# Passes of the up and gate products put twelve beside each level in the third and fourth turn

## The chip, the cores and the metric

One core of a Trainium2 chip runs the whole program. The metric is the device time of one execution in microseconds (us). Several executions are made, and the median is taken.

## The reference, cut to what matters

A block of 1024 tokens with 256 channels goes through an RWKV-style attention, a layer norm, a gated feed-forward product with Hadamard rotations, and a second layer norm.

```python
def step(S, inputs):                       # over 1024 tokens, 4 heads of 64
    kv = k_t[..., :, None] * v_t[..., None, :]
    out_t = einsum('bhn,bhnm->bhm', r_t, u * kv + S)
    S = kv + w_t[..., :, None] * S
out = (out - mean) * rsqrt(var + EPS)      # by head
y = _layernorm(x + (out * gamma + beta) * g @ W_o.T)
x_up, x_gate = xh @ W_up.T * ..., xh @ W_gate.T * ...   # xh = fwht(y * SU_ug), INTER = 1024
z = silu(x_gate) * x_up
result = _layernorm(y + fwht(z * SU_dp) @ W_down.T * ...)
```

## The kernel before, in words

The tokens are taken in four groups of 256 (G = 4), and each group has a turn. In its turn a group's attention is computed, and beside it the feed-forward product of the group before: its eight up and gate products (`up_gate`, one for each 128 of the 1024 inner channels, it = 0 to 7). One more stretch behind the fourth turn does the feed-forward product of the last group. Every engine has its own list of instructions, written out by hand in `first_turn`, `turn` (the second turn) and `late_turn` (the third and fourth, g = 2 and 3). Nothing reorders it: an instruction that waits on a semaphore holds up all that stand behind it on its engine.

On PE (TensorE, from L1131) the part that matters is this. `level(g, n)`, n = 0 to 6, are sixteen small matmuls (L1285) that give one level of the attention matrix A. Each level but the first waits until DVE has scaled `rq` (L829, `q_scaled`) and POOL has scaled `kq` (L431, `k_scaled`) with the level before. So passes of `up_gate` (L1401) stand between the levels. One `up_gate(r, it)` is twelve passes: gate and up half, two chunks of channels, and three products of high and low parts. It writes a PSUM bank, `UG_BANK[it % 2]`, and waits for `h_ready` of the product two before.

Behind the levels come `k_transpose` (L1301), `chunk(g, 0)`, `chunk(g, 1)` and `norm_transpose` (L1335). A chunk is the attention's output for 128 tokens (L1314 and L1317, `o_psum`), and then the product for the state (L1326, `st_psum`), which at chunk 0 waits for `kT_ready`. Chunk 1 waits for `S_ready`, the state that DVE updates from chunk 0 (`state(g, 0)`, L861). `norm_transpose` waits for `norm_ready`, which is the end of a chain: ACT squares the output when both chunks are there (`square`, L631), DVE reduces it (`group_norm`, L890 and L893), POOL takes the power (`group_rsqrt`, L436), DVE multiplies (`group_norm_apply`, L898). Between chunks and transposes PE has passes of `up_gate` and steps of `down_whole`, the down product of group g - 2 (L1414), sixteen steps in all, each a 128x128 by 128x256 product that the profile shows as two records (x2).

On ACT, `silu(r, it)` (L659) reads the gate half of a product and waits for `ug_psum`. In the fourth turn only, `silus` lets `h_high` (L674) follow, a copy of the finished product that waits for DVE's `swiglu` of the same `it`; in the third turn the product is kept whole and `wd_high` (L668) follows the first four. `rectangles(g, 5)` and `(g, 6)` (L620) copy the two widest levels into A, and chunk 0 waits for both. `kT_out` (L626) copies the transposed k, and the state product of chunk 0 waits for it.

On DVE, `level(g, n, between)` scales `rq`, then does `between`, a `swiglu` (L979), then the masked copies into A (L845, for n below 5), then the product of the decays for the next level (L834). `swiglu` waits for `silu_ready`, and in the fourth turn for `h_low` on POOL (L459), which frees one of four buffers.

Of the kernel before, what the change touches and what calls it, by code (L numbers as in the profile page):

```python
# [42 lines left out]
IT = INTER // P  # L43
# [89 lines left out]
def build(nc, d):  # L133
    with ExitStack() as ctx:  # L134
# [212 lines left out]
        def of_level(n):  # L347
            return level_pair[n % 2][:].rearrange("p (e x) -> p e x", e=2)[:, :, 0:J * CH * HALF]
# [184 lines left out]
        def _(act):  # L533
# [77 lines left out]
            def rectangles(g, n):  # L611

                Ln = LEVELS[n]
                act.wait_ge(level_psum, 2 * (7 * g + n + 1))
                act.wait_ge(A_copied, MASKED * (g + 1))
                src = of_level(n).rearrange("p e (a b l) -> p e a b l", a=J * CH, l=Ln)
                dst = A[:].rearrange("p e a (b h l) -> p e a b h l", h=2, l=Ln)
                for b in range(Q // (2 * Ln)):
                    lo = 2 * Ln * b
                    last = nc.scalar.copy(dst[lo:lo + Ln, :, :, b, 1], src[lo:lo + Ln, :, :, b])  # L620
                last.then_inc(A_squares, 1)
# [34 lines left out]
            def silu(r, it):  # L656
                act.wait_ge(ug_psum, IT * r + it + 1)
                act.wait_ge(h_ready, IT * r + max(it - 1, 0))
                nc.scalar.activation(sg[:, it % 2], half(UG_BANK[it % 2], 1), ACT.Silu,  # L659
                                     scale=wsu[:, IT + it:IT + it + 1]).then_inc(silu_ready, 1)  # L660
# [9 lines left out]
            def h_high(r, it):  # L670
                act.wait_ge(h_ready, IT * r + it + 1)
                if it == 0 and r == G:
                    act.wait_ge(dn_psum, r)
                nc.scalar.copy(hs[0][:, it], h[:, it % HB]).then_inc(hh_ready, 1)  # L674

            def silus(r, first=0, end=IT):
                for it in range(first, end):
                    silu(r, it)
                    if it > first and r not in h_whole:
                        h_high(r, it - 1)  # L680
                if r not in h_whole:
                    h_high(r, end - 1)
# [53 lines left out]
            def late_turn(g):  # L736

                x_rotated(g)
                bonus_out(g)
                diagonal(g)  # L740
                if g == 2:
                    for it in range(4):
                        silus(g, it, it + 1)
                        wd_high(it)
                else:
                    silus(g, 0, 4)
                rectangles(g, 5)
                rectangles(g, 6)
                silus(g, 4, 5)
                kT_out(g)  # L750
                silus(g, 5, 7)
                square(g)
                silus(g, 7, IT)
                if g < G - 1:
                    r_out(g + 1)
                affine(g)
                if g < G - 1:
                    v_out(g + 1)
                    g_out(g + 1)
                y_signed(g + 1)  # L760
# [15 lines left out]
            for g in range(2, G):  # L776
                late_turn(g)
# [5 lines left out]
        def _(dve):  # L783
# [191 lines left out]
            def swiglu(r, it):  # L975
                dve.wait_ge(silu_ready, IT * r + it + 1)
                dve.wait_ge(hl_ready, IT * r + it + 1 - HB)
                to = h_whole[r][:, it] if r in h_whole else h[:, it % HB]
                nc.vector.scalar_tensor_tensor(to, half(UG_BANK[it % 2], 0), wsu[:, it:it + 1], sg[:, it % 2],  # L979
                                               ALU.mult, ALU.mult).then_inc(h_ready, 1)  # L980
# [81 lines left out]
            def late_turn(g):  # L1062

                x_low(g)
                for n in range(7):
                    it = (None, 0, 1, 2, None, 3, 4)[n]
                    level(g, n, None if it is None else lambda: swiglu(g, it))
                    if g == G - 1 and n == 1:
                        moments2(g - 2, res2, res2_ready)
                    elif g == G - 1 and n == 4:  # L1070
                        norm2(g - 2, res2)
                swiglu(g, 5)
                state(g, 0)
                swiglu(g, 6)
                group_norm(g)
                if g < G - 1:
                    state(g, 1)
                swiglu(g, 7)
                group_norm_apply(g)
                if g < G - 1:  # L1080
                    r_u_k(g + 1)
                gate(g)
                moments1(g, halves(WO_BANK))
                norm1(g, halves(WO_BANK))
                if g == G - 1:
                    residual2(g - 1)
                y_butterfly(g + 1)
                if g < G - 1:
                    residual2(g - 1)
# [42 lines left out]
        def _(pe):  # L1132
# [251 lines left out]
            def up_gate(r, it, first=0, end=12):  # L1384

                if first == 0:
                    if r == 1:
                        pe.wait_ge(wu_lo_ready, 4)
                        pe.wait_ge(wg_lo_ready, 3 + it // 4)
                    if it == 0:  # L1390
                        pe.wait_ge(xl_ready, r + 1)
                        if r == 1:
                            pe.wait_ge(mixed_ready, 5 * 2 + 5)
                    if it <= 1 and r < G:
                        pe.wait_ge((v_ready, g_ready)[it], r + 1)
                    pe.wait_ge(h_ready, IT * r + max(it - 1, 0))
                b = UG_BANK[it % 2]
                terms = [(e, c, *p) for e in range(2) for c in range(CH) for p in ((1, 0), (0, 1), (0, 0))]
                for n in range(first, end):
                    e, c, wp, xp = terms[n]  # L1400
                    last = nc.tensor.matmul(half(b, e), (wu, wg)[e][wp][:, c, it * P:(it + 1) * P], xh[xp][:, c],  # L1401
                                            start=n % 6 == 0, stop=n % 6 == 5)
                if end == 12:
                    last.then_inc(ug_psum, 1)

            def down_whole(r, j, first=0, end=IT):

                if first == 0 and j == 0:
                    pe.wait_ge(wd_ready, IT // 2)
                    pe.wait_ge(res2_ready, r)  # L1410
                for it in range(first, end):
                    if j == 0:
                        pe.wait_ge(h_ready, IT * r + it + 1)
                    last = nc.tensor.matmul(half(DOWN_BANK[r], j), h_whole[r][:, it, j * Q:(j + 1) * Q], wdown[:, it],  # L1414
                                            start=it == 0, stop=it == IT - 1)
                if end == IT and j == J - 1:
                    last.then_inc(dn_psum, 1)
# [86 lines left out]
            def late_turn(g):  # L1504

                rotate_x(g)
                diagonal(g)
                at = 0
                for n in range(7):
                    level(g, n)  # L1510
                    to = at + (12, 12, 9, 9, 9, 9, 9)[n]
                    while at < to:
                        it, first = divmod(at, 12)
                        end = min(12, first + to - at)
                        up_gate(g, it, first, end)
                        at += end - first
                it, first = divmod(at, 12)
                k_transpose(g, False)
                chunk(g, 0, False)
                up_gate(g, it, first)  # L1520
                up_gate(g, 6)
                down_whole(g - 1, 0, 0, 2)
                chunk(g, 1, False)
                up_gate(g, 7)
                down_whole(g - 1, 0, 2, 7)
                norm_transpose(g)
                if g < G - 1:
                    channels(g + 1, "r", r_psum)
                down_whole(g - 1, 0, 7)
                down_whole(g - 1, 1, 0, 3)  # L1530
                add_x(g)
                w_o(g, added=True)
                if g < G - 1:
                    down_whole(g - 1, 1, 3, 5)
                    v(g + 1)
                    channels(g + 1, "g", g_psum)
                    y_transpose(g + 1)
                    down_whole(g - 1, 1, 5)
                else:
                    down_whole(g - 1, 1, 3)  # L1540
                    down(g, 0, 0, 4)
                    y_transpose(g + 1)
                    down(g, 0, 4)
# [92 lines left out]
```

## Time and profile before

| | us |
|---|---|
| median of 3 executions | 226.5 |
| lowest, highest | 226.1, 227.68 |
| the profiled execution | 227.62 |
| its span in the profile | 225.8 |
| mean granted clock of the profiled execution | 0.992 of full |

The span runs from the first to the last instruction of the profile. Some 1.8 us of the execution lie around it. In a row of a timeline, the first number is the start from the beginning of the span, and the second is how long the row's instructions take together. x4 is how many were merged into the row.

### The profile page before, as it was taken

To read this page: it belongs to the slowest core of one execution; us is meant where nothing else is said; L and a number is where in the kernel's file an instruction comes from. 1 tells how busy PE (TensorE), PEld (TensorE's weight loads), DVE (VectorE), ACT (ScalarE), POOL (GpSimd) and SP (SyncE) were. 2 spreads that over 40 slices of the span, in tenths; PEclk is the share of its full clock that TensorE was granted. 3 is DMA by queue.
4 is the path that set the end of the run, shared out by engine and by line. 5 is a ranking of instruction groups with operands and counts; after the bars stand their busy time and mean duration, and the time that the engine had idled before them with its cause. 6 is when DMAs were issued, how large, how long until landed. Compare 5 with 4: busy or idle time off the path is not lost. (4 is left out here: it accounts for less than half of the span.)

```text
span 225.8 us, 4200 instructions
## 1 busy us (share of the span) xinstructions
PE 212.3 (94%) x1564; PEld 175.9 (78%) x1564; DVE 133.4 (59%) x327; ACT 81.5 (36%) x178; POOL 91.3 (40%) x97
## 2 busy tenths in 40 slices
PE   7989989999899999988999999999999999998992
PEld 5658777676668699836788999877889997987991
DVE  2299999876926464675447743544497252616722
ACT  2124775422285014120685252122613432014420
POOL 1073447897761133049103451503147441103541
PEclk9999999999999999996999999999999999999999
DMA  6998000000120000000100000001000000000111
GB/s 148 350 366 314 3 0 4 0 0 1 34 64 0 3 0 3 1 0 0 32 17 0 3 0 3 1 0 48 3 0 26 23 3 0 0 0 3 48 46 46
DMA packets 5859, 9.00 MB, mean 40 GB/s; under 512 B 1424, under 2 KB 4176, under 8 KB 5456
## 3 DMA queue, kind: packets, MB, share of 16 engines
q1 hardware_dynamic: 5296, 8.49, 10.8%
q10 hardware_dynamic: 544, 0.25, 0.5%
q8 instruction: 12, 0.20, 0.4%
q14 instruction: 7, 0.06, 0.1%
HBM read 7.70 MB, written 1.05 MB: 39 GB/s over the span
## 5 line engine op out<-in xcount | busy, mean ns | idle before, releaser
L431 POOL TENSOR_TENSOR kq<-kq,wdec 128x256 f32<-128x256 f32 x28 | 25.8, 922 | 58.1 <-PE even_pair L1285 35.2
L659 ACT ACTIVATE sg<-bank,wsu 128x256 f32<-128x256 f32 x32 | 15.2, 474 | 47.8 <-PE bank L1401 47.8
L829 DVE TENSOR_TENSOR rq<-rq,wdec 128x256 f32<-128x256 f32 x28 | 13.1, 467 | 15.1 <-PE even_pair L1285 8.1
L1401 PE MATMUL bank<-xh_hi,wu_lo 128*128 128x256 f32 x64 | 20.2, 316 | 1.1 <-DVE h L979 1.1
L459 POOL TENSOR_TENSOR h_lo<-h,h_hi 128x256 fp32r<-128x256 f32 x16 | 11.7, 731 | 19.5 <-ACT h_hi L674 19.3
L1285 PEld LDWEIGHTS even_pair<-rq,kq 64*128 64x128 f32 x256 | 15.6, 187 | 3.9 <-issue 2.3
L1401 PE MATMUL bank<-xh_hi,wg_lo 128*128 128x256 f32 x64 | 18.7, 292 | 0.0
L1285 PE MATMUL even_pair<-rq,kq 64*128 64x64 f32 x256 | 17.7, 277 | 0.8 <-issue 0.5
L1401 PE MATMUL bank<-xh_lo,wg_hi 128*128 128x256 f32 x64 | 18.1, 283 | 0.0
L1401 PE MATMUL bank<-xh_hi,wu_hi 128*128 128x256 f32 x64 | 18.1, 282 | 0.0
L1401 PE MATMUL bank<-xh_lo,wu_hi 128*128 128x256 f32 x64 | 18.0, 282 | 0.0
L1401 PE MATMUL bank<-xh_hi,wg_hi 128*128 128x256 f32 x64 | 18.0, 282 | 0.0
L803 DVE SCALAR_TENSOR_TENSOR mixed<-bank,vec,xx 128x256 f32<-128x256 f32 x29 | 12.6, 476 | 7.1 <-PE bank L1193 4.9
L1285 PEld LDWEIGHTS odd_pair<-rq,kq 64*128 64x128 f32 x192 | 11.7, 187 | 3.5 <-DVE rq L829 1.8
L1401 PEld LDWEIGHTS bank<-xh_hi,wu_lo 128*128 128x128 f32 x64 | 12.1, 190 | 2.4 <-DVE h L979 1.3
L1285 PE MATMUL odd_pair<-rq,kq 64*128 64x64 f32 x192 | 13.3, 277 | 0.5 <-issue 0.2
L979 DVE SCALAR_TENSOR_TENSOR h<-bank,wsu,sg 128x256 f32<-128x256 f32 x16 | 7.7, 481 | 10.2 <-ACT sg L659 10.2
L845 DVE COPY_PREDICATED A<-const,even_pair 128x256 f32<-128x256 uint32 x24 | 11.3, 541 | 4.0 <-ACT A L608 4.0
L436 POOL TENSOR_TENSOR grs<-gvar,neghalf 128x8 f32<-128x8 f32 x4 | 6.6, 1644 | 14.9 <-DVE gvar L893 14.8
L1401 PEld LDWEIGHTS bank<-xh_hi,wg_lo 128*128 128x128 f32 x64 | 12.2, 191 | 0.3
L1401 PEld LDWEIGHTS bank<-xh_lo,wg_hi 128*128 128x128 f32 x64 | 12.2, 191 | 0.0
L1401 PEld LDWEIGHTS bank<-xh_hi,wg_hi 128*128 128x128 f32 x64 | 12.2, 191 | 0.0
(173 smaller groups left out, 528.1 us busy)
## 6 DMA issues: line engine op xcount, KB each, us to landing
wdownT<-wdown_dram SPq DMA_DIRECT2D x1, 1024.0 KB, 7.2
wup<-wup_dram SPq DMA_DIRECT2D x1, 1024.0 KB, 9.9
wgate<-wgate_dram SPq DMA_DIRECT2D x1, 1024.0 KB, 11.6
xtok<-xtok_dram SPq DMA_DIRECT2D x4, 256.0 KB, 3.3
xT<-xT_dram SPq DMA_DIRECT2D x3, 257.0 KB, 3.8
out_dram<-wdownT SPq DMA_DIRECT2D x3, 256.0 KB, 2.2
const<-const_dram SPq DMA_DIRECT2D x1, 417.0 KB, 7.7
xT<-xT_dram SPq DMA_DIRECT2D x1, 256.0 KB, 3.6
```

The source lines that it names most:

```text
L431: nc.gpsimd.tensor_tensor(kk, kk, ww, ALU.mult).then_inc(k_scaled, 1)
L436: nc.gpsimd.tensor_tensor(grs[:], gvar[:], neghalf[:], ALU.pow).then_inc(grs_ready, 1)
L459: nc.gpsimd.tensor_tensor(hs[1][:, it], h[:, it % HB], hs[0][:, it].bitcast(F32), ALU.subtract).then_inc(hl_ready, 1)
L659: nc.scalar.activation(sg[:, it % 2], half(UG_BANK[it % 2], 1), ACT.Silu, scale=wsu[:, IT + it:IT + it + 1]).then_inc(silu_ready, 1)
L803: last = nc.vector.scalar_tensor_tensor(mixed[:, i % 2, c], half(*mix_place(g, MIXES[i], c)), vcol("maa_" + MIXES[i], c), xx[:, g % 2, c], ...
L829: nc.vector.tensor_tensor(qq, qq, ww, ALU.mult).then_inc(q_scaled, 1)
L845: last = nc.vector.copy_predicated(A[:, e].rearrange("p a (b h l) -> p a b h l", h=2, l=Ln)[:, :, :, 1], masks[:, m0:m0 + HALF].bitcast(U3 ...
L979: nc.vector.scalar_tensor_tensor(to, half(UG_BANK[it % 2], 0), wsu[:, it:it + 1], sg[:, it % 2], ALU.mult, ALU.mult).then_inc(h_ready, 1)
L1285: last = nc.tensor.matmul(of_level(n)[:, e, a * HALF:(a + 1) * HALF].rearrange("p (b l) -> p b l", l=Ln), kq[lo:hi, g % 2, c, j * Q:(j + 1 ...
L1401: last = nc.tensor.matmul(half(b, e), (wu, wg)[e][wp][:, c, it * P:(it + 1) * P], xh[xp][:, c], start=n % 6 == 0, stop=n % 6 == 5)
```

## The change

In `late_turn`, PE's levels 0 to 6 get the whole products 0 to 6 behind them, twelve passes each. Before, they had 12, 12, 9, 9, 9, 9 and 9 (product 5 was cut after nine of its passes). Between chunk 0 and chunk 1, PE now has the twelve passes of product 7 and three steps of the down product. Before, it had the last three passes of product 5, the twelve of product 6 and two steps. Between chunk 1 and `norm_transpose`, four steps of the down product are left. Before, the twelve passes of product 7 and five steps stood there. ACT's and DVE's lists follow: on ACT a silu stands ahead of each rectangle, and products 6 and 7 ahead of `kT_out` and `square`; on DVE each level but the first has a `swiglu`.

```diff
--- before.py
+++ after.py
@@ -744,13 +744,14 @@
                         wd_high(it)
                 else:
                     silus(g, 0, 4)
+                silus(g, 4, 5)
                 rectangles(g, 5)
+                silus(g, 5, 6)
                 rectangles(g, 6)
-                silus(g, 4, 5)
+                silus(g, 6, 7)
                 kT_out(g)
-                silus(g, 5, 7)
+                silus(g, 7, IT)
                 square(g)
-                silus(g, 7, IT)
                 if g < G - 1:
                     r_out(g + 1)
                 affine(g)
@@ -1063,19 +1064,18 @@
 
                 x_low(g)
                 for n in range(7):
-                    it = (None, 0, 1, 2, None, 3, 4)[n]
+                    it = (None, 0, 1, 2, 3, 4, 5)[n]
                     level(g, n, None if it is None else lambda: swiglu(g, it))
                     if g == G - 1 and n == 1:
                         moments2(g - 2, res2, res2_ready)
                     elif g == G - 1 and n == 4:
                         norm2(g - 2, res2)
-                swiglu(g, 5)
+                swiglu(g, 6)
                 state(g, 0)
-                swiglu(g, 6)
+                swiglu(g, 7)
                 group_norm(g)
                 if g < G - 1:
                     state(g, 1)
-                swiglu(g, 7)
                 group_norm_apply(g)
                 if g < G - 1:
                     r_u_k(g + 1)
@@ -1505,24 +1505,15 @@
 
                 rotate_x(g)
                 diagonal(g)
-                at = 0
                 for n in range(7):
                     level(g, n)
-                    to = at + (12, 12, 9, 9, 9, 9, 9)[n]
-                    while at < to:
-                        it, first = divmod(at, 12)
-                        end = min(12, first + to - at)
-                        up_gate(g, it, first, end)
-                        at += end - first
-                it, first = divmod(at, 12)
+                    up_gate(g, n)
                 k_transpose(g, False)
                 chunk(g, 0, False)
-                up_gate(g, it, first)
-                up_gate(g, 6)
-                down_whole(g - 1, 0, 0, 2)
+                up_gate(g, 7)
+                down_whole(g - 1, 0, 0, 3)
                 chunk(g, 1, False)
-                up_gate(g, 7)
-                down_whole(g - 1, 0, 2, 7)
+                down_whole(g - 1, 0, 3, 7)
                 norm_transpose(g)
                 if g < G - 1:
                     channels(g + 1, "r", r_psum)
```

PE, third turn: from the state product of chunk 1 to the transposes of norm, before (L1401 are passes of product 7; the six in the middle are left out):

```order
L1326 MATMUL even_pair<-vs,kT 128x128 x2
L1401 MATMUL bank<-xh_hi,wu_lo 128x256
L1401 MATMUL bank<-xh_lo,wu_hi 128x256
L1401 MATMUL bank<-xh_hi,wu_hi 128x256
...
L1401 MATMUL bank<-xh_hi,wg_lo 128x256
L1401 MATMUL bank<-xh_lo,wg_hi 128x256
L1401 MATMUL bank<-xh_hi,wg_hi 128x256
L1414 MATMUL bank<-wdown,wup 128x256 x5
L1335 MATMUL even_pair<-const,norm 128x128 x4
L1227 MATMUL even_pair<-x_r,W_r 128x256 x4
```

The same place now, beginning one row ahead of the down product's steps that stand between the chunks:

```order
L1401 MATMUL bank<-xh_hi,wg_hi 128x256
L1414 MATMUL bank<-wdown,wup 128x256 x3
L1314 MATMUL odd_pair<-S,rq 128x128
L1317 MATMUL odd_pair<-vs,A 128x64 x2
L1314 MATMUL odd_pair<-S,rq 128x128
L1317 MATMUL odd_pair<-vs,A 128x64 x2
L1326 MATMUL even_pair<-vs,kT 128x128 x2
L1414 MATMUL bank<-wdown,wup 128x256 x4
L1335 MATMUL even_pair<-const,norm 128x128 x4
L1227 MATMUL even_pair<-x_r,W_r 128x256 x4
L1414 MATMUL bank<-wdown,wup 128x256 x4
```

The twelve passes and one of the five steps between L1326 on even_pair and L1335 are gone from there.

ACT, fourth turn: from the rectangle of level 5 (L620 on odd_pair) to the square (L631), before; L659 is silu, L674 the copy h_high, L626 the copy of kT:

```order
L620 COPY A<-odd_pair 32x8x32 x2
L620 COPY A<-even_pair 64x8x64
L659 ACTIVATE sg<-bank,wsu 128x256
L674 CAST h_hi<-h 128x256
L626 COPY kT<-odd_pair 128x512
L659 ACTIVATE sg<-bank,wsu 128x256 x2
L674 CAST h_hi<-h 128x256 x2
L631 ACTIVATE sq<-odd_pair 128x512
L659 ACTIVATE sg<-bank,wsu 128x256
```

The same place now:

```order
L620 COPY A<-odd_pair 32x8x32 x2
L659 ACTIVATE sg<-bank,wsu 128x256
L674 CAST h_hi<-h 128x256
L620 COPY A<-even_pair 64x8x64
L659 ACTIVATE sg<-bank,wsu 128x256
L674 CAST h_hi<-h 128x256
L626 COPY kT<-odd_pair 128x512
L659 ACTIVATE sg<-bank,wsu 128x256
L674 CAST h_hi<-h 128x256
L631 ACTIVATE sq<-odd_pair 128x512
```

A silu and an h_high now stand between the two rectangles, and the pair ahead of L626 belongs to product 6, the one that PE finishes last before the transposes of k. Before, it belonged to product 4.

## Rows read from the trace of the kernel before

**Rows 1.** The page: busy time of each engine (PEld is the weight load)
```profile
PE 212.3 (94%) x1564; PEld 175.9 (78%) x1564; DVE 133.4 (59%) x327; ACT 81.5 (36%) x178; POOL 91.3 (40%) x97
```

**Rows 2.** The waits of PE from 116 to 201 us, all there are: total, times, longest
```profile
PE even_pair L1285 <- issue: 0.5, 2, 0.3
PE odd_pair L1381 <- DVE yu L962: 0.2, 1, 0.2
PE odd_pair L1285 <- DVE rq L829: 0.2, 1, 0.2
```

**Rows 3.** Timelines of PE and DVE, third turn: from chunk 0 to norm_transpose
```profile
138.26 1.02 PE L1414 MATMUL bank<-wdown,wup 128*128 128x256 f32 x4
139.15 0.49 PE L1314 MATMUL odd_pair<-S,rq 128*128 128x128 f32 x2
...
140.14 0.56 PE L1317 MATMUL odd_pair<-vs,A 128*128 128x64 f32 x4
140.53 0.66 PE L1326 MATMUL even_pair<-vs,kT 128*128 128x128 f32 x4
140.95 0.36 PE L1401 MATMUL bank<-xh_hi,wu_lo 128*128 128x256 f32 x1
...
142.47 2.32 PE L1414 MATMUL bank<-wdown,wup 128*128 128x256 f32 x10
144.75 0.66 PE L1335 MATMUL even_pair<-const,norm 128*128 128x128 f32 x4
...
137.94 1.15 DVE L861 SCALAR_TENSOR_TENSOR S<-S,wdec,bank 64x64 f32<-64x64 f32 x4
```

**Rows 4.** Timelines of ACT, DVE and POOL, third turn: from square to norm
```profile
140.73 0.60 ACT L631 ACTIVATE sq<-odd_pair 128x512 f32<-128x512 f32 x1 [1.80 <-PE odd_pair L1317]
...
141.36 0.69 DVE L890 TENSOR_REDUCE gsum<-sq 128x8 f32<-128x512 f32 x1 [1.76 <-ACT sq L631]
...
142.34 1.64 POOL L436 TENSOR_TENSOR grs<-gvar,neghalf 128x8 f32<-128x8 f32 x1 [5.76 <-DVE gvar L893]
...
144.00 0.69 DVE L898 TENSOR_TENSOR norm<-odd_pair,grs 128x512 f32<-128x512 f32 x1
```

**Rows 5.** Timeline of PE, fourth turn: the last steps and norm_transpose
```profile
185.16 2.32 PE L1414 MATMUL bank<-wdown,wgate 128*128 128x256 f32 x10
187.44 0.66 PE L1335 MATMUL even_pair<-const,norm 128*128 128x128 f32 x4
```

**Rows 6.** Timelines of PE and ACT, fourth turn: around kT_out
```profile
176.80 0.28 PE L1401 MATMUL bank<-xh_hi,wg_hi 128*128 128x256 f32 x1
...
178.65 0.66 PE L1326 MATMUL bank<-vs,kT 128*128 128x128 f32 x4
...
176.37 0.47 ACT L659 ACTIVATE sg<-bank,wsu 128x256 f32<-128x256 f32 x1
...
177.70 0.58 ACT L626 COPY kT<-odd_pair 128x512 f32<-128x512 f32 x1
```

**Rows 7.** Timeline of PE, third turn: two levels with nine passes behind the first
```profile
125.11 1.11 PE L1285 MATMUL odd_pair<-rq,kq 64*128 64x64 f32 x16
...
127.42 1.11 PE L1285 MATMUL even_pair<-rq,kq 64*128 64x64 f32 x16
```

**Rows 8.** Timeline of PE: two gaps of the second turn, one of the end
```profile
101.93 1.13 PE L1201 MATMUL bank<-x_w,dw 128*128 128x256 f32 x4 [1.08 <-POOL x_w L418]
103.70 3.65 PE L1348 MATMUL odd_pair<-W_o,og 128*128 128x256 f32 x8 [0.65 <-DVE og L905]
...
149.56 1.90 PE L1348 MATMUL odd_pair<-W_o,og 128*128 128x256 f32 x8
...
208.75 0.38 PE L1401 MATMUL bank<-xh_hi,wu_lo 128*128 128x256 f32 x1 [1.09 <-DVE h L979]
```

**Rows 9.** Windows: stretch and its us, busy us of five engines, then PE's clock
```profile
103.00:104.00 1.00, 0.35 (x2) 0.30 (x2) 1.00 (x3) 0.38 (x1) 1.00 (x2) 0.84 0.00 0
104.00:107.00 3.00, 3.00 (x8) 2.37 (x8) 1.31 (x4) 0.00 (x0) 3.00 (x3) 0.50 0.00 0
```

## The prediction

> **What bounds the kernel now.** I read four views, in this order: the page, the waits, the timelines and the windows. The page shows PE busy for 212.3 us of the 225.8 us span, 94% [rows 1]. The waits say where the rest is. In the two turns that the change touches, 116 to 201 us, PE waits 0.9 us in all [rows 2]. So these turns are PE's list, packed from end to end. PE's sum of work stays the same, since no matmul is added or taken away. The change can win at most those 0.9 us. It can lose whatever cover it takes from a chain that is only just hidden.
>
> The timelines show such a chain in front of `norm_transpose`. The last output matmul of chunk 1 starts at 140.14 and takes until 140.70 [rows 3]. ACT's square starts at 140.73, DVE's reduce at 141.36, POOL's power at 142.34, DVE's norm at 144.00, and it ends at 144.69 [rows 4]. PE starts the transposes at 144.75 [rows 3]. From 140.70 to 144.75 are 4.05 us, each link starting as the one before it ends. In this time PE does the state product (from 140.53), twelve passes (from 140.95) and five steps of the down product (from 142.47). The cover fits the chain almost to the tenth.
>
> A page rule names another measure. The Trainium skill, "Perfetto Trace Analysis", section "Identifying the Most-Contended Engine", says that matmul busy time is a poor measure of TensorE's headroom, and that the busy share of the weight loads is a better one. By the one measure PE has 6% left, by the other 22% (weight loads take 78% [rows 1]). Taken alone, the second would let one hope that PE absorbs a lost cover. The waits of 0.9 us speak against it here, and the sum goes by these.
>
> **The price of a pass and of a step.** Twelve passes run from 140.95 to 142.47, 1.52 us [rows 3]. A down step is two records. Ten records take 2.32 us and four take 1.02 us [rows 3], so three steps are 1.30 us, 0.433 us for one. Five steps are then 2.16 us and end at 144.63. PE starts the transposes 0.12 us later, which is the wait that it already has. The fourth turn repeats it: 185.16 plus 2.16 is 187.32, and the transposes start at 187.44 [rows 5].
>
> **Term 1, the cover ahead of `norm_transpose`.** Twelve passes and one step leave the place between chunk 1 and the transposes, 1.52 + 0.43 = 1.95 us. Four steps (1.73 us) remain. In the third turn PE is then done at 140.95 + 1.73 = 142.68 and waits for 144.75, measured from an unmoved chunk 1. That is a wait of 2.07 us where there were 0.12. Nothing in the chain gets shorter. No link stands behind another piece of work in the rows, and ACT, DVE and POOL do the same instructions as before. Behind the waiting instruction stand the projection for the next group, more down steps, `w_o` and so the next turn. All of them wait, and the work moved ahead was paid for in PE time before. So +1.95 us in each of two turns, +3.90. From both sides: the four durations in the chain sum to 0.60 + 0.69 + 1.64 + 0.69 = 3.62 us [rows 4], so even with no time between the links it shrinks by 0.43, to +1.5 a turn. At the dear end a link could be late by one silu of 0.47 us [rows 6], +2.4 a turn. I take 1.95, since both turns show the same chain.
>
> **Term 2, ahead of chunk 1.** It waits for the state, DVE from 137.94 for 1.15 us, to 139.09, and PE starts at 139.15 [rows 3]. That was tight also, because the `swiglu` of product 5 stood ahead and could only come after its last three passes, behind chunk 0. Now product 6 is done ahead of chunk 0, so the state starts earlier. PE has twelve passes and three steps in between, 1.52 + 1.30 = 2.82 us. So no wait, and some 1 us of cover to spare, in the wrong place. Value 0, bounds -0.1 and 0.2.
>
> **Term 3, the levels.** A level with nine passes takes 127.42 - 125.11 = 2.31 us [rows 7]. With twelve it is about 0.38 more, 2.69. The level's answers have more time, so no level starts later. DVE has a `swiglu` more in level 4, of the size of a silu (0.47 [rows 6]), against 0.38 more time, which a cover of over a microsecond takes. The wait of 0.2 us for `rq` in the fourth turn [rows 2], behind a level with nine passes, goes. The other two waits of this kind stand behind levels that had twelve already. Value -0.2, bounds -0.5 and +0.5.
>
> **Term 4, `kT_out` in the fourth turn.** In ACT's list silu and `h_high` of product 6 now stand ahead of `kT_out`. Before, they were of product 4, done long ago. `h_high` waits for DVE's `swiglu` of the same product. From silu to `kT_out` took 177.70 - 176.37 = 1.33 us, and `kT_out` takes 0.58 [rows 6]. The silu of product 6 can start 0.3 us after the last pass starts, and from there the rows add up to 0.3 + 1.33 + 0.58 = 2.2. ACT is free of the rectangle only about 0.1 later, 2.3. The state product of chunk 0 comes 178.65 - 176.80 = 1.85 us after that last pass [rows 6]. PE waits 0.45 us. In the third turn there is no `h_high`, and silu is done before the transposes of k are. Value +0.45, bounds 0 and +0.9 (the rectangle of level 6 also stands behind an `h_high` now, and might be late by as much).
>
> **The sum.** 3.90 + 0 - 0.2 + 0.45 = +4.15 us. On the profiled execution's 227.62 us (span 225.8, 1.8 around it) this is 231.8. On the median, 226.5, it is 230.65. The profiled execution lies 1.1 above its median.
>
> **The clock.** In the second turn PE had gaps of 1.08 and 0.65 us within three microseconds [rows 8]. The granted clock then fell inside 103 to 104 us and stood at 0.50, the level of 1.2 GHz, from 104 to 107 [rows 9]. `w_o` took 3.65 us instead of 1.90 [rows 8], 1.75 us dearer. After a single gap of 1.09 us [rows 8] no such thing is seen. A wait of 2.07 us is longer than both gaps together, so a fall may follow either new wait. The price of one lies between 0 and 1.75 us, of two between 0 and 3.5. As typical I take what the highest of the executions before has over the median, 227.68 - 226.5 = 1.2 us. It is nearest to the one fall that the rows show, and allows for executions without any. The forecast is 230.65 + 1.2 = 231.8 us.
>
> The Trainium skill, "TensorE: Matmul & The Clock Gate", section "What you observe" and the text behind it, says that the monitor runs freely and doesn't start with the kernel. By this rule the same wait costs in some executions and not in others. Then runs would spread by one or two falls, and the median could lie at either rival below. The three times of before, 1.6 us from lowest to highest, don't contradict it.
>
> **Rivals.**
> *The clock stays up.* The same waits, no fall, 230.65 us. For it: one gap of 1.09 us did nothing, and the work on both sides of the new waits is dense. Against it: their length.
> *The clock falls behind both waits.* 230.65 + 2 x 1.75 = 234.1 us. For it: the two waits are alike, and the work behind each is bound by PE. Against it: the windows show just one fall in the whole kernel.
> *One turn's wait only.* If the third turn's chain or the fourth's found another cover, the sum is about +2.2, 228.7 us. No row speaks for it.
> *Not slower.* The chain in front of the transposes could be long only because its links share their time with silus, `swiglu` and the split on POOL, all of which leave or stand earlier now. PE is done at 142.68, and chunk 1's outputs at 140.70. So it would have to shrink from 4.05 to 2.0 us to cost nothing, and terms 3 and 4 would leave 226.5 + 0.25 = 226.75 us. The point from which it decides is each link at half its length. Against it, the gaps between the links are under 0.1 us [rows 4], so there is little but the operations themselves.
>
> **How the numbers follow.** A difference of about 1% can be told from no change here. Forecast (the waits and about one fall) 0.40, clock up 0.29, two falls 0.20, one turn's wait 0.06, not slower 0.05. Slower by over 1% means above 228.8 us: all but the last two and a slice of those, 0.92. Within 1% 0.06, faster by over 1% 0.02. The range reaches down to the clock-up case with its terms at their cheap ends (230.65 - 0.8 - 0.3), 229.5, and up to two falls (234.1) with a little more, 234.5.
>
> **What would show it.** In the new trace `norm_transpose` (L1335) waits some 2 us for DVE's norm in both late turns, 4 us in total. The chain from chunk 1 keeps its 4.05 us. L1326 waits about 0.45 us for ACT's kT in the fourth turn and not in the third. L1285 loses the wait for `rq`. The granted clock shows 0.50 for about three microseconds behind a wait or it doesn't. It would be wrong if L1335 started without a wait, if PE's waits from 116 to 206 us summed to less than 2 us, or if PE's list ran at another pace between the waits at full clock.

## The result, and the profile after

| | before | changed |
|---|---|---|
| median of 4 executions, us | 227.09 | 230.56 |
| lowest, highest, us | 226.1, 227.87 | 229.7, 231.36 |
| profiled execution, us | 227.62 | 229.79 |
| its span, us | 225.8 | 228.0 |
| its mean granted clock | 0.992 | 1.0 |

The changed kernel is slower, by a ratio of 1.0155 with a 95% interval of 1.0086 to 1.0224. Forecast were 231.8 us, in a range of 229.5 to 234.5.

The four times of the changed kernel come in two pairs. 229.7 and 229.79 us have a mean granted clock of 1.0, and 231.33 and 231.36 us have 0.993. Before has the same two levels, 226.1 and 226.5 us low, 227.68 and 227.87 us high. Level against level the change costs about 3.5 us (229.75 against 226.3, 231.35 against 227.8). The profile of before was taken at the high level and that of the changed kernel at the low one, so their spans differ by 2.2 us only. The second turn, which the change doesn't touch, hides the rest. This is `w_o` of that turn in the changed kernel, in the timeline of PE:

```profile
103.80 1.99 PE L1348 MATMUL odd_pair<-W_o,og 128*128 128x256 f32 x8 [0.65 <-DVE og L906]
```

It took 3.65 us in the profile of before [rows 8]. That is the fall of the clock that only one of the two profiles has.

So I compare stages and not spans. The first column of the table runs from level 0 of the third turn to level 0 of the fourth, the second from there to the last `rotate_x` (the start of its row, L1381). The starts of before, and below them those of the changed kernel, are these:

```profile
117.16 1.11 PE L1285 MATMUL even_pair<-rq,kq 64*128 64x64 f32 x16
...
159.58 1.11 PE L1285 MATMUL even_pair<-rq,kq 64*128 64x64 f32 x16
...
197.91 1.12 PE L1381 MATMUL odd_pair<-yu,const 128*128 128x512 f32 x2
```

```profile
115.60 1.11 PE L1285 MATMUL even_pair<-rq,kq 64*128 64x64 f32 x16
...
159.76 1.11 PE L1285 MATMUL even_pair<-rq,kq 64*128 64x64 f32 x16
...
200.09 1.13 PE L1381 MATMUL odd_pair<-yu,const 128*128 128x512 f32 x2
```

| us | third turn | fourth turn |
|---|---|---|
| before | 42.42 | 38.33 |
| changed | 44.16 | 40.33 |
| longer | 1.74 | 2.00 |

Where the 3.74 us are is seen in the view of PE's waits, from 116 to 206 us (line waited for, total, times, longest), where before had [rows 2]:

```profile
PE even_pair L1335 <- DVE norm L899: 3.6, 2, 1.8
PE even_pair L1285 <- issue: 0.5, 2, 0.2
PE bank L1326 <- ACT kT L626: 0.2, 1, 0.2
PE odd_pair L1381 <- DVE yu L963: 0.2, 1, 0.2
```

The first row is new and is the change's price: two waits at `norm_transpose`. The wait for `rq` is gone, and one for kT has come. These are the timelines of PE, ACT, DVE and POOL in the third turn, to be read beside [rows 3, 4]:

```profile
140.33 0.56 PE L1317 MATMUL odd_pair<-vs,A 128*128 128x64 f32 x4
140.72 0.66 PE L1326 MATMUL even_pair<-vs,kT 128*128 128x128 f32 x4
141.22 1.89 PE L1414 MATMUL bank<-wdown,wup 128*128 128x256 f32 x8
144.94 0.66 PE L1335 MATMUL even_pair<-const,norm 128*128 128x128 f32 x4 [1.82 <-DVE norm L899]
...
140.92 0.60 ACT L631 ACTIVATE sq<-odd_pair 128x512 f32<-128x512 f32 x1 [2.10 <-PE odd_pair L1317]
141.55 0.69 DVE L891 TENSOR_REDUCE gsum<-sq 128x8 f32<-128x512 f32 x1 [2.21 <-ACT sq L631]
142.52 1.64 POOL L436 TENSOR_TENSOR grs<-gvar,neghalf 128x8 f32<-128x8 f32 x1 [6.06 <-DVE gvar L894]
144.19 0.69 DVE L899 TENSOR_TENSOR norm<-odd_pair,grs 128x512 f32<-128x512 f32 x1 [0.58 <-POOL grs L436]
```

The last output matmul ends at 140.33 + 0.56 = 140.89, and the transposes start at 144.94. That is 4.05 us, to the hundredth what it was, and each of the four links shown has its old length. The fourth turn repeats it, from 185.57 to 189.62. PE's four steps (eight records, 1.73 us without the drain of the last) end at 142.95. It then stands for 1.99 us. The wait column says 1.82, because a row's modelled end reaches into the wait. From 100 to 204 us the granted clock is 1.00 in the windows of this profile, so here neither wait brought a fall:

```profile
100.00:204.00 104.00, 97.62 (x742) 85.44 (x741) 52.65 (x142) 36.76 (x84) 36.04 (x37) 1.00 0.03 9
```

### The profile page after: what moved, and what is told of

Same layout as the page of the kernel before. It is cut to its first block and busy times, and to the rows that moved or that the text cites. A ratio compares the mean times of both kernels' runs of the same rounds, so it can differ in the third digit from the quotient of the medians.

```text
span 228.0 us, 4200 instructions
## 1 busy us (share of the span) xinstructions
PE 211.3 (93%) x1564; PEld 175.3 (77%) x1564; DVE 132.2 (58%) x327; ACT 81.4 (36%) x178; POOL 91.1 (40%) x97
## 5 line engine op out<-in xcount | busy, mean ns | idle before, releaser
L659 ACT ACTIVATE sg<-bank,wsu 128x256 f32<-128x256 f32 x32 | 15.1, 473 | 46.4 <-PE bank L1401 46.3
L1401 PE MATMUL bank<-xh_hi,wu_lo 128*128 128x256 f32 x64 | 20.7, 323 | 1.1 <-DVE h L980 1.1
L1401 PE MATMUL bank<-xh_hi,wg_lo 128*128 128x256 f32 x64 | 18.1, 283 | 0.0
L1401 PE MATMUL bank<-xh_lo,wg_hi 128*128 128x256 f32 x64 | 18.1, 283 | 0.0
L1401 PE MATMUL bank<-xh_hi,wu_hi 128*128 128x256 f32 x64 | 18.1, 283 | 0.0
L1401 PE MATMUL bank<-xh_lo,wu_hi 128*128 128x256 f32 x64 | 18.0, 282 | 0.0
L1401 PE MATMUL bank<-xh_hi,wg_hi 128*128 128x256 f32 x64 | 18.0, 282 | 0.0
L1401 PEld LDWEIGHTS bank<-xh_hi,wu_lo 128*128 128x128 f32 x64 | 12.1, 189 | 2.7 <-DVE h L980 1.3
L1401 PEld LDWEIGHTS bank<-xh_hi,wg_hi 128*128 128x128 f32 x64 | 12.3, 192 | 0.0
L1401 PEld LDWEIGHTS bank<-xh_lo,wg_hi 128*128 128x128 f32 x64 | 12.3, 192 | 0.0
L1401 PEld LDWEIGHTS bank<-xh_hi,wg_lo 128*128 128x128 f32 x64 | 12.2, 191 | 0.0
L1401 PEld LDWEIGHTS bank<-xh_lo,wu_hi 128*128 128x128 f32 x64 | 12.2, 190 | 0.0
```

## The experiments

What was open after this: is each turn's cost its own (one_turn), is it idle time of PE (warm_wait) and is it a matter of where the cover stands (seven_steps, nine_steps, no_cover), is the wait for kT `h_high`'s (kt_first), and where do the falls of the clock come from (fill_after, fill_before, no_cover, no_cover_warm, fill_after_2).

**one_turn.** `late_turn_old` holds the three lists of before.

```diff
             for g in range(2, G):
-                late_turn(g)
+                (late_turn, late_turn_old)[g - 2](g)
```

> The third turn as in the changed kernel, the fourth as before. Theory: the cost is one wait in each turn, and they add up. From level 0 of the third turn to level 0 of the fourth 44.15 us as changed (before 42.42), from there to the last rotate_x 38.3 us as before (changed 40.3). At full clock about 227.9 us. Rival: a lost cover is partly given back in the next turn; then the two stages together gain less than 1.75 us over before.

The starts, in its timeline of PE (the helper's lines are shifted by the added function):

```profile
117.14 1.11 PE L1340 MATMUL even_pair<-rq,kq 64*128 64x64 f32 x16
...
161.30 1.11 PE L1340 MATMUL even_pair<-rq,kq 64*128 64x64 f32 x16
...
199.60 1.13 PE L1436 MATMUL odd_pair<-yu,const 128*128 128x512 f32 x2
```

44.16 us for the third turn and 38.30 for the fourth. The one execution at full clock took 228.08 us, the three others 229.3 to 229.7 at 0.990 or 0.991. The third turn keeps its whole loss, and nothing of it is given back in the fourth. The costs add up. This profile is of an execution at 0.990, and its windows show 0.50 from 104 to 107 us, in the second turn, and 1.00 from 108 us to 204. So behind the third turn's new wait there is no fall in it either.

**kt_first.** The changed kernel but for one step in ACT's list of the fourth turn.

```diff
-                silus(g, 6, 7)
+                silu(g, 6)
                 kT_out(g)
+                if g not in h_whole:
+                    h_high(g, 6)
```

> The changed kernel, with ACT's kT_out ahead of h_high of product 6 in the fourth turn. Theory: the wait of 0.4 us at the state product of chunk 0 in the fourth turn is h_high's doing; it goes, and as the chain to norm_transpose begins behind it, the fourth turn is 0.4 us shorter (from level 0 to the last rotate_x 39.9 us instead of 40.3). Rival: the wait only moves, to norm_transpose or to chunk 1, and the turn stays at 40.3 us.

In the changed kernel the timelines of ACT and PE show silu, `h_high`, `kT_out` and the state product that waits:

```profile
178.89 0.47 ACT L659 ACTIVATE sg<-bank,wsu 128x256 f32<-128x256 f32 x1
179.91 0.41 ACT L674 CAST h_hi<-h 128x256 fp32r<-128x256 f32 x1 [0.55 <-DVE h L980]
180.22 0.58 ACT L626 COPY kT<-odd_pair 128x512 f32<-128x512 f32 x1
...
180.05 0.56 PE L1317 MATMUL odd_pair<-vs,A 128*128 128x64 f32 x4
180.85 0.71 PE L1326 MATMUL bank<-vs,kT 128*128 128x128 f32 x4 [0.24 <-ACT kT L626]
```

In kt_first the same rows are

```profile
180.63 0.47 ACT L659 ACTIVATE sg<-bank,wsu 128x256 f32<-128x256 f32 x1
181.02 0.59 ACT L626 COPY kT<-odd_pair 128x512 f32<-128x512 f32 x1
...
182.19 0.66 PE L1328 MATMUL bank<-vs,kT 128*128 128x128 f32 x4
```

`kT_out` follows silu at once, and the state product waits for nothing. The fourth turn takes 201.38 - 161.51 = 39.87 us instead of 40.33. The wait went, and 0.46 us with it. The lowest time is 229.23 us, where the changed kernel had 229.7. The profiled execution took 231.11 us at a clock of 0.993, the dearer of the changed kernel's two levels, so it shows where that level comes from. Both new waits are in it, up to 146.69 and 190.91 us, and just one fall, in the second turn. These are its windows there and behind the two waits (PE's clock is the third number from the end):

```profile
104.00:106.00 2.00, 2.00 (x5) 1.65 (x6) 1.53 (x4) 0.00 (x0) 2.00 (x2) 0.50 0.04 8
...
146.00:148.00 2.00, 1.31 (x8) 1.24 (x9) 0.63 (x1) 0.00 (x0) 1.13 (x1) 1.00 0.01 4
...
190.00:192.00 2.00, 1.09 (x7) 1.04 (x8) 0.69 (x1) 0.39 (x1) 0.82 (x2) 1.00 0.00 0
```

**fill_after, fill_before and fill_after_2.** Three constant matmuls in the gaps of the second turn, in the changed kernel (twice) and in the one before. They write a bank that is free there and compute nothing that is used.

```diff
                 mix_gate(g + 2)
+                keep_warm(2, constant, WO_BANK)
                 dec1(g + 2)
+                keep_warm(1, constant, WO_BANK)
                 w_o(g)
```

> The changed kernel with two constant matmuls ahead of dec1 and one ahead of w_o in the second turn, that is in the two gaps of 1.08 and 0.65 us. Theory A: the clock falls only behind the gaps of the second turn, and the new 2 us waits cause no fall. Then these matmuls cost nothing and all executions show the full clock, at about 229.8 us, with no spread beyond 0.3 us; the executions at 231.3 us that the changed kernel had are gone. Rival B: the new waits cause falls too. Then some executions still lie near 231.3 us at a mean granted clock of 0.993, and a profile that shows one has it behind norm_transpose.

> The kernel before with the same three constant matmuls. Theory A: all executions at about 226.1 us (the fastest of before), at full clock; median 1.0 us or more under before's. Between this run and the changed kernel with the same matmuls stand 3.7 us, the sum of the waits (1.75 + 2.0 by the stages of the two traces). Rival B would leave before's spread of 226.1 to 227.9 us as it is, if the falls had nothing to do with these gaps.

fill_before took 226.31 us, and its 12 executions lie between 225.97 and 226.52 with a mean clock of 0.996 or more. The kernel before ran beside it and the later ones 51 times. In 15 of those its mean clock was 0.993 or less and its time 227.4 us or more. Four of the 15, at 229.7 to 230.1 us, lie another 2 us above the rest with the same clock, and nothing on record says why. With the gaps filled this did not happen in 12 executions of fill_before, nor in the 22 of seven_steps and nine_steps below, which hold the same matmuls. The median did not move by more than its interval (ratio 0.9988, 0.9969 to 1.0008), because most executions of before don't fall either.

fill_after took 230.02 us. Four of its executions lie between 229.66 and 230.03, and one took 231.87 at a mean clock of 0.997. A sixth is told of at the end. As one execution fitted neither theory, it was run again:

> The changed kernel with the constant matmuls in the second turn again, for more executions and a profile. Theory A: the 2 us waits bring no fall; stages 44.16 and 40.33 us, the profile at full clock from 100 to 204 us, and executions at 229.7 to 230.0 us. Rival B: a share of the executions, at least one in five, lies 1.5 us or more higher, as one at 231.87 us did.

The median is 229.85 us. Five executions lie between 229.67 and 230.09. One took 234.19 at a mean clock of 0.951. The profiled one, at 229.72 us, shows full clock from 100 to 204 us, here in the windows:

```profile
100.00:204.00 104.00, 99.14 (x749) 86.53 (x748) 52.61 (x142) 36.77 (x84) 36.06 (x37) 1.00 0.03 9
```

The typical execution has no fall, as theory A says. Between fill_before and fill_after, taken side by side, stand 3.7 us (230.02 against 226.31), as expected, and 3.5 with the median of fill_after_2. Theory A's "no spread" failed, though: two executions of eleven are dearer, by 1.9 and 4.3 us, and neither was the profiled one. The first, at a clock of 0.997, resembles the four executions of before that are 2 us dearer than others of the same clock, and before doesn't have the new waits. The second, at 0.951, has no counterpart. Whether a new wait brought a fall in it stays open.

**warm_wait.** On top of fill_after, four constant matmuls in the new waits.

```diff
                 down_whole(g - 1, 0, 3, 7)
+                keep_warm(4, constant)
                 norm_transpose(g)
```

> The changed kernel with the constant matmuls in the second turn and four more constant matmuls (4 x 0.43 = 1.73 us) ahead of norm_transpose in each late turn. Theory: the 2.0 us there are idle time of PE, and the matmuls fit into them: 229.8 us as without them, wait at norm_transpose 0.2 us, both turns at 44.16 and 40.33 us. Rival: part of the 2 us is PE's own (the modelled ends of its matmuls), and then the turns get longer by over 0.3 us each.

229.97 us, and PE's waits from 114 to 210 us are now

```profile
PE even_pair L1285 <- issue: 0.5, 2, 0.2
PE bank L1326 <- ACT kT L626: 0.2, 1, 0.2
PE odd_pair L1381 <- DVE yu L963: 0.2, 1, 0.2
```

3.5 us of matmuls were added and the turns are 44.15 and 40.32 us long, as before them. The four matmuls end at 144.69 us and the transposes start at 144.95, so at least 1.73 of the 1.99 us were idle time of PE, and the last 0.26 stayed empty.

**seven_steps.** On top of fill_after.

```diff
                 up_gate(g, 7)
-                down_whole(g - 1, 0, 0, 3)
                 chunk(g, 1, False)
-                down_whole(g - 1, 0, 3, 7)
+                down_whole(g - 1, 0, 0, 7)
```

> The changed kernel with the constant matmuls in the second turn, and the three down steps from between the chunks put behind chunk 1 (seven steps ahead of norm_transpose). Theory: the loss is cover that went in front of chunk 1, where it isn't wanted. Moving three steps of 0.43 us cuts the wait at norm_transpose from 2.0 to about 0.7 us in each turn, and chunk 1, with twelve passes of cover alone, starts just as the state is ready. Each late turn 1.3 us shorter, 42.85 and 39.0 us; time about 227.2 us. Rival: the wait moves to chunk 1, which then waits for the state by 1 us or more, and the time stays over 228.5 us.

227.42 us, turns of 42.95 and 39.12. The wait at `norm_transpose` is 1.1 us in two, and chunk 1 shows none. The same work, 1.2 us a turn cheaper for standing on the other side of chunk 1. The 0.1 us by which it falls short of the expectation lies in the first matmuls of chunk 1, where one row of two takes 0.48 us instead of 0.38. DVE's state ends there at 138.21 us, 0.05 ahead of them. Whether they wait for its last part was not settled.

**no_cover and no_cover_warm.** The opposite, on top of fill_after, first with the wait left idle and then with eight constant matmuls in it.

```diff
                 chunk(g, 1, False)
-                down_whole(g - 1, 0, 3, 7)
+                keep_warm(8, constant)            # no_cover_warm only
                 norm_transpose(g)
                 ...
-                down_whole(g - 1, 0, 7)
+                down_whole(g - 1, 0, 3)
```

> The changed kernel with the constant matmuls in the second turn, and no step at all between chunk 1 and norm_transpose (the four go behind it). Theory: the stretch from the last output matmul of chunk 1 to norm_transpose doesn't change, 4.05 us, and PE waits 3.7 us in it; the turns become 1.73 us longer each, 45.9 and 42.05 us, time about 233.3 us at full clock. On the clock, theory A (a single wait does not bring a fall) expects full clock here too; rival B expects that a wait of 3.7 us brings a fall of about 3.4 us length behind it in most executions, 1.7 us more for each, and mean granted clocks of 0.985 to 0.993.

236.59 us, over the 233.3 that the waits alone would give. The timelines of PE and the windows (PE's clock is the third number from the end) show why:

```profile
140.55 0.56 PE L1317 MATMUL odd_pair<-vs,A 128*128 128x64 f32 x4
145.16 1.11 PE L1335 MATMUL even_pair<-const,norm 128*128 128x128 f32 x4 [3.55 <-DVE norm L899]
146.07 3.62 PE L1227 MATMUL even_pair<-x_r,W_r 128*128 128x256 f32 x8
...
143.00:144.00 1.00, 0.00 (x0) 0.00 (x0) 0.81 (x3) 0.00 (x0) 1.00 (x1) 0.68 0.00 0
144.00:150.00 6.00, 4.84 (x14) 4.03 (x15) 0.69 (x1) 0.27 (x1) 1.61 (x2) 0.50 0.00 1
150.00:151.00 1.00, 1.00 (x6) 0.90 (x5) 0.66 (x2) 1.00 (x3) 0.00 (x0) 0.91 0.00 0
194.00:198.00 4.00, 3.98 (x13) 3.27 (x14) 0.69 (x1) 1.02 (x2) 0.00 (x0) 0.57 0.00 0
```

The chain is again 4.05 us, 141.11 to 145.16. This time the clock falls while PE still waits, and stays at 1.2 GHz until it is past 150 us. The projection behind takes 3.62 us, where it takes 1.89 at full clock. The fourth turn has a wait of the same length, up to 194.02 us, and a fall too. This one starts behind the wait and stands at 0.50 from 195 to 198 us, with 1.00 on both sides. All four executions have a mean clock of 0.985 or less. So for a wait of this length rival B was right and theory A wrong, and the fall of the third turn, close to 7 us, was twice as long as B expected.

> The kernel without a step between chunk 1 and norm_transpose, with eight constant matmuls (3.5 us) in that wait in each late turn. Theory: what no_cover lost beyond its two waits, 236.5 against 233.3 us, is the clock that fell behind the idle 3.6 us. With PE busy there the clock stays up, and the time is 233.3 to 233.6 us. Rival: the 3.2 us come from something else (a later wait of DVE or ACT that the moved steps bring), and then the time stays near 236.5 us with PE at full clock.

233.35 us, with 45.86 and 42.04 us for the turns, and no wait at `norm_transpose`. With PE busy in the same places the clock stays up, and 3.2 us are gone: they were the clock.

**nine_steps.** On top of kt_first and fill_after, with the cover put back.

```diff
                 up_gate(g, 7)
-                down_whole(g - 1, 0, 0, 3)
                 chunk(g, 1, False)
-                down_whole(g - 1, 0, 3, 7)
+                down_whole(g - 1, 0)
+                down_whole(g - 1, 1, 0, 1)
                 norm_transpose(g)
                 if g < G - 1:
                     channels(g + 1, "r", r_psum)
-                down_whole(g - 1, 0, 7)
-                down_whole(g - 1, 1, 0, 3)
+                down_whole(g - 1, 1, 1, 3 if g < G - 1 else 4)
 # and behind w_o in the fourth turn down_whole(g - 1, 1, 4) in place of (g - 1, 1, 3),
 # on ACT affine(g) ahead of r_out(g + 1), on DVE gate(g) ahead of r_u_k(g + 1)
```

> The changed kernel's levels, with nine down steps (3.9 us) between chunk 1 and norm_transpose and none between the chunks, kT_out ahead of h_high of product 6, and affine and gate ahead of r_out and r_u_k so that w_o need not wait; constant matmuls in the second turn. Theory: with the cover back, twelve passes beside each level cost nothing, and the wait for rq in the fourth turn stays gone: third turn about 42.4 us (before 42.42), fourth about 38.1 (before 38.33), time 226.0 to 226.3 us, level with or 0.2 us under before with the same constant matmuls. Rival: twelve passes beside each level cost something themselves, or w_o or the transposes of y wait instead: 226.8 us or more.

225.92 us. Its timeline of PE:

```profile
138.26 0.48 PE L1315 MATMUL odd_pair<-S,rq 128*128 128x128 f32 x2
139.64 0.66 PE L1327 MATMUL even_pair<-vs,kT 128*128 128x128 f32 x4
140.14 4.05 PE L1415 MATMUL bank<-wdown,wup 128*128 128x256 f32 x18
144.03 0.60 PE L1336 MATMUL even_pair<-const,norm 128*128 128x128 f32 x4
```

Nine steps (eighteen records) fill the place to the end, and the transposes don't wait: norm is done at 143.80 us (DVE's L900), 0.23 before they start. The turns are 157.93 - 115.73 = 42.20 and 196.06 - 157.93 = 38.13 us, shorter than before's by 0.22 and 0.20. This version beats both kernels. Against before the ratio is 0.9965, with an interval of 0.9945 to 0.9985. All its executions lie between 225.58 and 226.41 us. A part of this ratio may be the constant matmuls in the second turn, as before has executions with a fall and this one has none there. Against fill_before (226.31), which has the same matmuls, it gains 0.4 us, and so do the two turns. How much of the last 0.4 us is the wait for `rq`, and how much the other moves, was not taken apart.

## Why the prediction was right, and where it was not

*What bounds the late turns.* Held. PE's list is packed, and the loss is nearly the sum of its waits. The measure by the weight loads' busy share ("Perfetto Trace Analysis", "Identifying the Most-Contended Engine" in the Trainium skill) would have left room for more. The runs side with the waits: the busy share of PE barely moved, 94% to 93%, while the time rose by 1.6%.

*Term 1.* The mechanism held, place and length of the wait too: 2.07 us were forecast and 1.99 measured. The term was mis-sized, 1.95 us a turn against 1.74 in the third. Twelve passes were priced at 1.52 us as a block of their own, and the first pass of a block costs 0.2 where a following one costs 0.12. Moved, the passes join the block of their level and that switch is paid once less. This explains 0.09. The fifteen passes cost 1.81 us in the levels (from level 0 to the state product of chunk 0, 20.62 us for 18.81). The stretch between the two state products is 0.06 shorter (4.50 for 4.56), and the one to the transposes 4.22 in both. The other tenth is in chunk 1 itself. Its first two matmuls took 0.49 us before [rows 3], where the state was ready 0.06 us ahead of them. In the changed kernel it is ready at 138.09, 1.35 us ahead, and they take 0.38:

```profile
139.44 0.38 PE L1314 MATMUL odd_pair<-S,rq 128*128 128x128 f32 x2
```

In seven_steps and nine_steps, where the state is ready 0.05 and 0.06 us ahead, they take 0.48 again. The profile puts down no wait for this, so that they wait for the state's last part is likely and not shown. Term 2 had this at 0, with a bound of -0.1.

*Term 2.* Held: no wait ahead of chunk 1. That spare cover stood there is shown by seven_steps.

*Term 3.* Held: the wait for `rq` is gone, and no level starts late. The fourth turn's level 3 comes 2.67 us behind level 2, where it came 2.57 with nine passes and the wait. So 0.26 us of the 0.36 that three passes cost were free, against 0.2 in the sum.

*Term 4.* Held, and kt_first shows the cause. 0.45 us were forecast. PE stood from 180.44 (180.05 and the 0.39 that the output matmuls take) to 180.85, 0.41, and the turn gave back 0.46.

*The sum.* 4.15 us were forecast and 3.74 measured in the stages, 3.5 to 3.7 between executions at one clock.

*The clock.* This step failed. The prediction put 1.2 us on one further fall in a typical execution, "as a wait of 2.07 us is longer than both gaps together". The new waits bring no fall in a typical execution. The profiles of the changed kernel, of one_turn, of kt_first and of fill_after_2 show none behind them. The 0.993 of two executions is the level that before has too, and kt_first's profile at that level has its only fall in the second turn. The forecast of 231.8 us is too high by this term, and lies in the range because the range spans both rivals. The rival that the clock stays up is the one that came true. It gave 230.65 us, against a measured 230.56. Most of that closeness is luck: between the medians the change cost 3.47 us, 0.68 less than the sum, and the median of before rose from 226.5 to 227.09 with its fourth execution, so that the base was 0.59 too low. The two nearly cancel. The Trainium skill, "TensorE: Matmul & The Clock Gate", section "What's actually happening", says that the monitor doesn't start with the kernel, and the prediction took from it that the same wait costs in some executions only. The 15 of 51 of before agree with that, but they belong to the gaps of the second turn.

*Not slower.* Fell. Where PE waits for norm, the chain took 4.04 to 4.06 us each time: in the changed kernel, in one_turn, kt_first, seven_steps and no_cover. One reading behind this rival was wrong. Not all gaps between the links are under 0.1 us: in [rows 4] the reduce ends at 142.05 and the power starts at 142.34, 0.29 later. In between DVE takes 0.17 us for another small step, `gvar` (L893), a fifth link that the sum of four durations left out. The value of term 1 doesn't change by it, only its lower bound, to some 1.7 us.

## What to carry to other kernels

Where a packed engine does filler work, look which chain each filler covers and how long that chain is. Here some 1.95 us of filler a turn moved from a place where a chain of 4.05 us needed it to places that had enough, and nearly the whole of it came back as a wait (0.12 us before, 1.99 after). The sum of work tells nothing of this. Filler is best counted from the far end of the longest chain: give that its 4 us first, and spread what is left. When a copy that must itself wait for another engine (here ACT's `h_high`, for DVE) is put ahead of a copy that a third engine needs (here `kT_out`, for PE), ask what the third engine pays.

## What was not expected of the hardware

Two gaps of 1.08 and 0.65 us with little between them go with a fall of TensorE's clock in 15 of 51 executions, and the falls are gone when the gaps are filled. A single wait of 2.0 us with full work on both sides brought none in any of four profiles. Two waits of 3.7 us, one a turn, lowered the mean clock in four executions of four, and the one profile has a fall at each. Constant matmuls kept the clock up at no cost that could be measured: of the 53 executions of the runs with filled gaps (without no_cover and the one told of below), 52 had a mean clock of 0.995 or more, and one, of fill_after_2, had 0.951. They are worth trying wherever a wait can't be removed.

One execution of fill_after took 1160 us. Its profile shows PE busy for 1152.6 us, with a recorded granted clock of 1.00, and a row of four matmuls of 128x256 (L1151) takes 5.63 us where it takes 1.10 in fill_after_2. Nothing in the kernel explains it, it did not come again, and the comparisons leave it out.
